# A windowed-attention block with an MLP: other orders in the first batch, in the MLP's sends and around the rounding copy, and two heads joined in three VectorE operations

**Profile.** One profiled execution on the slowest core, in us unless ns is written; L12 is line 12 of the kernel. 1 busy time (PEld: TensorE's weight loads), 2 busy tenths in 40 slices (PEclk: granted clock), 3 DMA queues, 4 the chain that ended last, 5 costly groups with the idle time before them and its releaser, 6 DMA issues.

```text
span 4987.7 us, 289241 instructions
## 1 busy us (share of the span) xinstructions
PE 4775.3 (96%) x109308; PEld 3917.1 (79%) x109308; DVE 4086.5 (82%) x8754; ACT 3930.3 (79%) x8309; POOL 3912.2 (78%) x4457
## 2 busy tenths in 40 slices
PE   5899999999999999999999999999999999999999
PEld 4687787878878788787877878778787877878877
DVE  6787878878788887878878788787887878888787
ACT  5787878778787777878778787787877878777787
POOL 5786868868688786878868788686886868878687
PEclk9899999999999999999999999999999999999999
DMA  4343343433434344353433434334343343534334
GB/s 125 96 143 115 111 154 102 152 106 121 142 100 161 101 128 128 102 166 101 134 119 105 162 99 145 112 111 154 102 152 100 125 138 98 166 100 127 125 106 163
DMA packets 374740, 622.61 MB, mean 125 GB/s; under 512 B 38761, under 2 KB 241226, under 8 KB 374282
## 3 DMA queue, kind: packets, MB, share of 16 engines
q1 hardware_dynamic: 372720, 618.28, 39.8%
q10 hardware_dynamic: 1562, 0.50, 0.0%
HBM read 310.35 MB, written 308.28 MB: 124 GB/s over the span
## 4 chain that ended last, share of the span: by engine, by line
PE 25%; POOL 18%; issue 15%; DVE 14%; ACT 10%; DMA 8%; SPq 6%; DVEq 3%; ACTq 0%; POOLq 0%
PE psum L734 10%; PE psum L720 10%; POOL probs L391 7%; POOL hT_lower L398 5%; DVE normed L1067 4%; DMA h_raw_odd<-turned_rows 4%; SPq L276 4%; DVE stats L961 3%; ACT normed L779 3%; POOL rstd L430 3%; DVE normed L1060 3%; DMA turned_rows<-probs 2%; DMA h_raw_even<-turned_rows 2%; ACT probs L819 2%; ACT hT_upper L790 2%
## 5 line engine op out<-in xcount | busy, mean ns | idle before, releaser
L779 ACT ACTIVATE normed<-stream,shift,rstd 128x96 f32 (+1 forms) x2176 | 811.0, 461 | 277.5 <-DVE probs L1008 266.2
L391 POOL TENSOR_TENSOR probs<-probs,prob_inv 128x512 f32<-128x512 f32 x771 | 783.0, 1043 | 294.1 <-DVE prob_inv L1038 293.8
L430 POOL TENSOR_TENSOR rstd<-variance,minus_half 128x16 f32<-128x16 f32 (+1 forms) x265 | 795.7, 3003 | 20.7
L808 ACT ACTIVATE gelu_odd<-psum 128x512 f32<-128x512 f32 x768 | 419.0, 599 | 480.0 <-PE psum L658 477.4
L961 DVE BATCH_NORM_STATS2 stats<-stream 128x6 f32 (+2 forms) x4224 | 719.0, 244 | 19.4 <-issue 11.4
L1030 DVE TENSOR_REDUCE prob_sum<-probs 128x8 f32<-128x512 f32 x771 | 522.8, 678 | 191.6 <-ACT probs L819 190.1
L398 POOL TENSOR_TENSOR hT_lower<-h_raw_odd,hT_upper 96x512 fp32r<-96x512 f32 x258 | 331.7, 1286 | 404.4 <-ACT hT_upper L790 392.7
L734 PEld LDWEIGHTS psum<-w_w,gelu_odd 128*64 128x64 f32 x12288 | 511.3, 137 | 59.6 <-issue 59.6
L1022 DVE TENSOR_TENSOR probs<-psum,row_max 128x512 f32<-128x512 f32 x771 | 533.3, 692 | 26.6
L1015 DVE TENSOR_REDUCE row_max<-psum 128x8 f32<-128x512 f32 x771 | 526.9, 683 | 30.7 <-PE psum L645 20.1
L734 PEld LDWEIGHTS psum<-w_w,gelu_even 128*64 128x64 f32 x12288 | 511.2, 137 | 48.3 <-issue 48.3
(11 more groups left out here) (100 smaller groups left out, 11490.4 us busy)
## 6 DMA issues: line engine op xcount, KB each, us to landing
turned_rows<-probs SPq DMA_DIRECT2D x416, 384.0 KB, 2.4
h_raw_odd<-turned_rows SPq DMA_DIRECT2D x242, 384.0 KB, 3.9
stream<-in_x SPq DMA_DIRECT2D x272, 192.0 KB, 3.5
h_raw_even<-turned_rows SPq DMA_DIRECT2D x130, 384.0 KB, 3.6
out<-stream SPq DMA_DIRECT2D x256, 192.0 KB
stream<-in_x SPq DMA_DIRECT2D x272, 180.0 KB
out<-stream SPq DMA_DIRECT2D x256, 180.0 KB
oT<-turned_rows SPq DMA_DIRECT2D x112, 384.0 KB, 3.5
```

What stands on the lines that cost most here:

```text
L391: nc.gpsimd.tensor_tensor(block_h, block_h, inv, ALU.mult).then_inc(probs_ready, 1)
L430: nc.gpsimd.tensor_tensor(flat(rstd), variance[:, 0:n], minus_half[:, 0:n], ALU.pow)\
L779: last = nc.scalar.activation(normed1[:, t, :], stream[:, slot, t * C:(t + 1) * C], ACT.Identity, bias=shift1[:, index, t:t + 1], scale=rs ...
```

**Old kernel.**

| what | value |
|---|---|
| time, median of 3 runs | 4981.71 us (4978.55 to 4986.31) |
| the profiled execution | 4989.5 us, span 4987.7 us |
| busy: TensorE matmul / VectorE / ScalarE / GpSimd | 96% / 82% / 79% / 78% of the span |
| first batch, two transposes of `normed1` one step apart | start at 175.05 and 188.63 us |
| first batch, 150 to 200 us | TensorE busy 41.42, ScalarE 38.94, VectorE 39.31 of 50 us; granted clock 0.88 |
| first batch, around 176 us: send issued, fetch issued, `hT_upper` starts | 176.12, 176.67, 180.87 us |
| first batch, start: first send issued, first fetch issued, first `hT_upper` starts | 23.25, 29.29, 34.27 us |
| later batch, first maxima of two steps, with statistics of the next batch | 2587.42 and 2597.59 us |
| the same, first and second step of the batch | 2546.80 and 2556.60 us |
| one MLP stage, quarters of 34 us from 2405 us | TensorE busy 33.90, 33.58, 33.02, 32.54 us; clock 1.00 |

**Computes.**

```python
xs = jnp.roll(x, shift=(-4, -4), axis=(1, 2))
win = xs.reshape(4, 32, 8, 32, 8, 96).transpose(0, 1, 3, 2, 4, 5).reshape(-1, 64, 96)
h = _ln(win, ln1_g, ln1_b)
q = jnp.einsum('ntc,chd->nthd', h, wq) + bq      # k and v alike
scores = jnp.einsum('nqhd,nkhd->nhqk', q, k) * (1.0 / np.sqrt(32))
attn = jax.nn.softmax(scores, axis=-1)
o = jnp.einsum('nhqk,nkhd->nqhd', attn, v)
win = win + jnp.einsum('nqhd,hdc->nqc', o, wo) + bo
h2 = _ln(win, ln2_g, ln2_b)
win = win + jax.nn.gelu(h2 @ w1 + b1, approximate=False) @ w2 + b2
# back to (4, 256, 256, 96) and rolled by (4, 4)
```

**Patch.** The edits are of four kinds. (1) Head 2 gets PSUM bank 5 and head 1 bank 4, so that heads 1 and 2 lie in neighbouring banks in order; VectorE takes head 0 alone, then one maximum and one difference over heads 1 and 2 (1024 elements a partition), and the sums over heads 0 and 1 together and head 2 alone. Semaphore counts go from three to two per unit, so the exponentials of heads 1 and 2 both wait for the joined difference. (2) On ScalarE the exponential of head 1 goes ahead of the rounding copy `hT_upper`. (3) In the MLP, SyncE sends the normalised unit to DRAM (`send_h1`) ahead of the second part of the store. (4) In the first batch, SyncE fetches unit s+3 ahead of sending unit s+4, loads four units first instead of six and then one or two a step; VectorE clears rows, sets constants and turns the first unit at other places, and each step's `first_statistics` comes after the attention add.

```diff
@@ -146,7 +146,7 @@
 
-        S_BANKS = (1, 5, 4)
+        S_BANKS = (1, 4, 5)
         PT_BANKS = (2, 7, 3)
...
@@ -323,10 +324,10 @@
                     fetch_late(batch + i + 4, n)
+                    if i >= 2:
+                        send_h1(batch + BATCH + i + 1, turned1_late)
                     if i % 2:
                         store(batch_row + i // 2, 1, slice(3, 6))
-                    if i >= 2:
-                        send_h1(batch + BATCH + i + 1, turned1_late)
                 for i in range(BATCH - 4, BATCH):
@@ -336,18 +337,17 @@
 
-            for n in range(6):
+            loaded = 4
+            for n in range(loaded):
                 load_unit(n)
             for s in range(-5, BATCH):
-                if -1 <= s + 3 and 0 <= s + 4 <= BATCH + 2:
-                    send_h1(s + 4, turned1_early)
                 if s >= -3:
                     fetch_h1(s + 3, (s + 3) % 2)
-                if s < 0:
-                    load_unit(2 * s + 16)
-                    load_unit(2 * s + 17)
-                else:
-                    load_unit(s + 16)
+                if 0 <= s + 4 <= BATCH + 2:
+                    send_h1(s + 4, turned1_early)
+                for n in range(loaded, min(loaded + (2 if -2 <= s < 5 else 1), SLOTS)):
+                    load_unit(n)
+                    loaded = n + 1
                 if s in (7, 9, 13):
@@ -495,7 +495,7 @@
                 calls = iter(range(FIRST_CALLS))
-                pool.wait_ge(consts_set, 5)
+                pool.wait_ge(half_set, 1)
                 finish1(next(calls), 0, 0, 1)
...
@@ -618,7 +618,7 @@
                     if g == 0:
-                        need(shift_done, HEADS * (u - 1) + 2)
+                        need(shift_done, 2 * u)
                     else:
@@ -634,7 +634,7 @@
                 need(v_copied, 2 * u + 1)
-                need(shift_done, HEADS * u)
+                need(shift_done, 2 * u)
                 for quad in range(QUADS):
...
@@ -814,7 +814,7 @@
             def exps(u, buffer, h):
-                act.wait_ge(shift_done, HEADS * u + h + 1)
+                act.wait_ge(shift_done, 2 * u + min(h, 1) + 1)
                 block_p = probs[:, buffer, h, :, :]
@@ -839,9 +839,9 @@
                     copy_qk(front, 1)
-                copy_hT_upper(u + 3, 1 - half, 0)
                 if not absent(middle):
                     exps(middle, 1 - half, 1)
+                copy_hT_upper(u + 3, 1 - half, 0)
                 if not absent(back):
@@ -886,9 +886,8 @@
             act.sem_inc(gelu_done, GELU_AHEAD)
-            act.wait_ge(rows_cleared, 6)
+            act.wait_ge(rows_cleared, 3)
             act.dma_start(wo_w[ONES:ONES + 1, :], bo.rearrange("(a n) -> a n", a=1)).then_inc(weights_in, 16)
-            act.wait_ge(consts_set, 5)
 
@@ -940,12 +939,13 @@
 
-            nc.vector.memset(minus_half[:, :], -0.5).then_inc(consts_set, 1)
-            for rows in (qkv_w[C:P, :, :], wo_w[C:P, :], w1_w[C:P, :], h_raw[0][C:P, :], h_raw[1][C:P, :], oT[C:P, :]):
+            nc.vector.memset(minus_half[:, :], -0.5).then_inc(half_set, 1)
+
+            def clear(rows):
                 nc.vector.memset(rows, 0.0).then_inc(rows_cleared, 1)
-            dve.wait_ge(rows_cleared, 6)
-            for t in (*h_raw, oT):
-                nc.vector.memset(t[ONES:ONES + 1, :], 1.0).then_inc(consts_set, 1)
+
+            for rows in (qkv_w[C:P, :, :], wo_w[C:P, :], w1_w[C:P, :]):
+                clear(rows)
 
@@ -970,16 +970,32 @@
             dve.sem_inc(attn_added, 1)
-            for n in range(3):
-                first_statistics(n)
+            first_statistics(0)
+            clear(oT[C:P, :])
+            first_statistics(1)
+            for t in h_raw:
+                clear(t[C:P, :])
+            dve.wait_ge(rows_cleared, 6)
+            for t in (oT, *h_raw):
+                nc.vector.memset(t[ONES:ONES + 1, :], 1.0).then_inc(consts_set, 1)
+            first_statistics(2)
             dve.wait_ge(weights_in, 16 * (N_WEIGHT_DMAS + 1))
...
                 .then_inc(weights_ready, 1)
+            def turn_h1(u, turned):
+                if not (isinstance(u, int) and u == 0):
+                    wait_apart(dve, h1_left, 16 * u)
+                dve.wait_ge(ln1_ready, u + 1)
+                nc.vector.transpose(
+                    turned.rearrange("p (b w t r) -> p t b w r", b=CBLOCKS, t=TILES, r=4),
+                    normed1[:, :, :].rearrange("p t (b w r) -> p t b w r", b=CBLOCKS, r=4)).then_inc(h1_turned, 1)
+
+            turn_h1(0, turned1_early)
             dve.wait_ge(bias_folded, 1)
-            dve.wait_ge(consts_set, 5)
+            dve.wait_ge(consts_set, 4)
 
@@ -1001,38 +1017,32 @@
 
-            def turn_h1(u, turned):
-                if not (isinstance(u, int) and u == 0):
-                    wait_apart(dve, h1_left, 16 * u)
-                dve.wait_ge(ln1_ready, u + 1)
-                nc.vector.transpose(
-                    turned.rearrange("p (b w t r) -> p t b w r", b=CBLOCKS, t=TILES, r=4),
-                    normed1[:, :, :].rearrange("p t (b w r) -> p t b w r", b=CBLOCKS, r=4)).then_inc(h1_turned, 1)
-
-            def maxima(u, h):
-                if h == 0:
+            def scored(first, heads):
+                return psum[:, S_BANKS[first]:S_BANKS[first] + heads, :].rearrange("p h (t k) -> p h t k", k=WT)
+
+            def maxima(u, first, heads):
+                if first == 0:
                     dve.wait_ge(scores_done, u + 1)
-                nc.vector.tensor_reduce(
-                    row_max[:, h, :], psum[:, S_BANKS[h], :].rearrange("p (t k) -> p t k", k=WT),
-                    AXIS.X, ALU.max).then_inc(max_step, 1)
-
-            def shift(u, buffer, h):
-
-                dve.wait_ge(max_step, HEADS * u + h + 1)
+                nc.vector.tensor_reduce(row_max[:, first:first + heads, :], scored(first, heads),
+                                        AXIS.X, ALU.max).then_inc(max_step, 1)
+
+            def shift(u, buffer, first, heads):
+
+                dve.wait_ge(max_step, 2 * u + min(first, 1) + 1)
                 nc.vector.tensor_tensor(
-                    probs[:, buffer, h, :, :], psum[:, S_BANKS[h], :].rearrange("p (t k) -> p t k", k=WT),
-                    row_max[:, h, :].unsqueeze(2).to_broadcast((P, TILES, WT)),
+                    probs[:, buffer, first:first + heads, :, :], scored(first, heads),
+                    row_max[:, first:first + heads, :].unsqueeze(3).to_broadcast((P, heads, TILES, WT)),
                     ALU.subtract).then_inc(shift_done, 1)
 
-            def sums(u, buffer, h):
-
-                dve.wait_ge(exp_done, HEADS * u + h + 1)
-                nc.vector.tensor_reduce(prob_sum[:, h, :], probs[:, buffer, h, :, :],
+            def sums(u, buffer, first, heads):
+
+                dve.wait_ge(exp_done, HEADS * u + first + heads)
+                nc.vector.tensor_reduce(prob_sum[:, first:first + heads, :], probs[:, buffer, first:first + heads, :, :],
                                         AXIS.X, ALU.add).then_inc(sum_step, 1)
...
 
-                dve.wait_ge(sum_step, HEADS * (u + 1))
+                dve.wait_ge(sum_step, 2 * (u + 1))
                 if not (isinstance(u, int) and u == 0):
@@ -1094,15 +1104,14 @@
                 if not absent(middle):
-                    for h in range(HEADS):
-                        maxima(middle, h)
-                        shift(middle, 1 - half, h)
-                    sums(middle, 1 - half, 0)
-                    sums(middle, 1 - half, 1)
+                    for first, heads in ((0, 1), (1, 2)):
+                        maxima(middle, first, heads)
+                        shift(middle, 1 - half, first, heads)
+                    sums(middle, 1 - half, 0, 2)
                 if not (isinstance(index, int) and index < 1):
...
                 if not absent(middle):
-                    sums(middle, 1 - half, 2)
+                    sums(middle, 1 - half, 2, 1)
                     invert_sums(middle)
@@ -1113,15 +1122,14 @@
                     if s >= -AHEAD:
-                        extra = [lambda: first_statistics(s + 8)] if s + 8 < BATCH + AHEAD + 1 else []
-                        attention_step(s, s % 2, s, extra)
-                    else:
+                        attention_step(s, s % 2, s)
+                    if s + 8 < BATCH + AHEAD + 1:
                         first_statistics(s + 8)
-                    if s == -4:
+                    if -5 < s < BATCH + AHEAD - 5:
+                        turn_h1(s + 5, turned1_early)
+                    if s == -3:
                         for halves in h2T:
                             constant_rows(*halves)
-                    if s + 5 < BATCH + AHEAD:
-                        turn_h1(s + 5, turned1_early)
                     if s in (6, 8, 12):
```

More of the change, by code:

```diff
@@ L161, in swin_block @@
         consts_set = sem("consts_set")
+        half_set = sem("half_set")
         passed = sem("passed")
@@ L588, in _ @@
```

(4 more changed lines are left out.)

**Effect.** Faster: a run takes 1.6% less time than it did.

The changed kernel takes 4901.4 us (4900.0 to 4903.39, 4 runs) against 4981.78 us before: a ratio of 0.9838, 95% interval 0.9821 to 0.9855, or 80.4 us less. The forecast was 4944 us in a range of 4912 to 4970: the right direction, but less than half of the gain, and outside the range.

The account below looks back on a forecast made before the run. Three limits: the first batch by a loop of about 13.6 us a step, later attention by VectorE in some steps, the MLP by TensorE. 4981.7 - 19 - 5 + 10 - 24 = about 4944 us, range 4912 to 4970.

Parts of the forecast that it names:

- Later attention stages: forecast a loss of 10 us: In 15 later attention stages, joined operations start a step's last sum about 0.1 us later: a loss of 10 us.
- MLP stages: forecast 24 us: In 16 MLP stages, sending before the second store cuts queue time in every second unit: 1.5 us each, 24 us.
- First batch: forecast 24 us: First batch: fetch ahead of the send saves net 1.1 us over 17 steps, about 19 us; earlier start some 5 us.
- The start was booked at 5 us: First batch's start: four loads ahead of the first send instead of six bring it forward by some 5 us.
- The strongest way to the other side, 5030 us,: Joined difference delays ScalarE's copies 0.3 us every step, MLP returns nothing: 72 us against 24 us, about 5030 us.

**Why the direction was right and the size was not.**

**The main cause.** Three orders bring the gain, and the joined operations, which give the change its name, take some of it back. The largest is one line of ScalarE: with head 1's exponential ahead of the rounding copy `hT_upper`, and nothing else changed, the kernel before went from 4984.2 to 4921.1 us (-63 us). With that line put back in the changed kernel, the time went from 4901.4 to 5007.3 us (+106 us), which is slower than before the change. The fetch ahead of the send in the first batch alone gave -36 us, the MLP's send ahead of the second store alone -18 us. The joined maximum, difference and sum alone cost +81 us.

Means over the 15 attention stages behind the first batch and the 15 MLP stages ahead of the last; the last two columns are waits in one attention stage, of VectorE's sums for the exponentials and of GpSimd's product for the reciprocal of the sums:

| kernel | time, us | first MLP starts | attention stage | MLP stage | sums' waits | GpSimd's waits |
|---|---|---|---|---|---|---|
| before | 4981.8 | 280.15 | 169.15 | 134.96 | 10.8 | 17.4 |
| whole change | 4901.4 | 248.78 | 168.20 | 132.30 | 14.1 | 14.4 |
| only the exponential ahead | 4921.1 | 270.31 | 165.29 | 134.75 | 1.9 | 11.5 |
| only the joined operations | 5065.5 | 279.84 | 173.89 | 135.31 | 25.1 | 22.7 |
| whole change, sums of heads 0 and 1 apart | 4870.8 | 249.16 | 166.15 | 132.51 | 4.3 | 11.0 |

The sums' waits alone do not order the kernels: the changed kernel has more of them than the kernel before and a shorter stage, with 4.2 us less work for VectorE in each (138.8 against 143.0 us busy). GpSimd's waits do better. The last sum of a step releases the reciprocal, and this releases GpSimd's product, which TensorE's transposes of the probabilities wait for. Before the change:

```profile
2595.34 3.05 POOL L391 TENSOR_TENSOR probs<-probs,prob_inv 128x512 f32<-128x512 f32 x3 [1.42 <-DVE prob_inv L1038]
```

Where GpSimd waits about 11 us a stage the stage takes 165.3 and 166.2 us, at 14.4 us it takes 168.2, at 17.4 us 169.2 and at 22.7 us 173.9 us. GpSimd's instructions also have the largest share of the chain in the later attention stages, before (about 36%) and after (about 52%); VectorE's have 5%. How much of a wait is paid differs from step to step. With only the exponential ahead, the last sum of the fourth step came 0.33 us earlier and the step got 0.33 us shorter; in the fourteenth it came 0.65 us earlier and the step got 0.05 us shorter (means of the 15 stages). ScalarE works in the order of its program; an exponential behind a copy that nobody needs yet is late by about 0.52 us, the distance from one start to the next. This agrees with the Trainium skill, "Perfetto Trace Analysis", section "Tensor Engine Instruction (MATMUL, LD_WEIGHTS)", which says of the execution queues of ScalarE and VectorE that they are strictly first in, first out.

**Later attention stages: forecast a loss of 10 us, measured a gain of 14 us in the two traces, and 10 us at the least. This is the step that failed, by its sign.** It is about half of the 50 us that the forecast sum was short of the traces. The prediction laid the joined operations and the new ScalarE order together into one sum, found the last sum of a step 0.1 us later, and booked that as a loss. For the step that it read this is right: 6.92 us after the first maximum, 6.83 us before. It missed two things. First, it was the net of two large terms, -3.85 us a stage for the order and, beside the order, +2.91 us for the join (168.20 - 165.29), and the prediction did not price them apart. Second, it took one step for all. In the first eight steps of a stage the last sum came 0.05 us later (6.92 against 6.87 us after the first maximum, means of 15 stages), but in the ninth to the fifteenth 0.30 us earlier (7.19 against 7.49 us). In one stage before the change the second sum of VectorE waited 0.90 to 1.34 us from the eleventh to the fifteenth step; in three of them the rounding copy had waited 0.43 to 0.68 us for its fetch with head 1's exponential behind it. The first eight steps took the same before and after (81.15 and 81.21 us), and from the ninth to the sixteenth it was 73.08 before and 72.22 us after: nearly all of the gain lies in the steps that were not looked at.

**MLP stages: forecast 24 us, measured 40 us in 15 stages and 2 us in the last.** The mechanism holds: the send of the next batch's unit stood behind a store, VectorE waited for it, and TensorE ran dry late in the stage. The term was mis-sized. It booked 1.5 us a stage; the order alone gives about 2.2 us in a usual stage, the whole change 2.65 us. In the four quarters of a stage TensorE had been busy for 133.04 of 136 us, and in the changed kernel it was busy for 135.12 us (34.00, 34.00, 33.97 and 33.15): 2.1 of the 2.96 us that were lacking came back, where 1.5 us were booked. Part of the gain hangs on the attention part as well: with only the rounding copy put back ahead, the MLP stages grew from 132.30 to 133.89 us. How the one stage hands this to the other wasn't settled.

**First batch: forecast 24 us, measured 31.4 us.** The mechanism holds: the fetches had 31% of the chain from 50 to 280 us before, and none of it in the changed kernel. The forecast was 1.1 us net a step, 2.0 us less waiting for the fetch and 0.9 us of new waiting for the joined difference. In the mean of the last 14 steps the fetch ahead alone gave 2.0 us (13.97 to 11.94 us) and the whole change 1.3 us (12.65 us), so 0.7 us were taken back and not 0.9 us. The new wait is there, 0.79 us of idle time of ScalarE in a step; with the rounding copy put back into it most steps took 11.94 instead of 12.46 us. The step of 13.58 us that the prediction went by was one of the shortest, so that the net from it, 1.1 us to the 12.46 us of most steps, matches the forecast by luck. The start was booked at 5 us for the four loads ahead of the first send; the first `hT_upper` came from 34.27 to 26.76 us, 7.5 us earlier. Of these 1.9 us come with the fetch ahead alone (32.34 us); how the rest is shared between the loads and the work of VectorE that was moved wasn't taken apart.

**The strongest way to the other side, 5030 us,** was that the joined difference holds up ScalarE's copies in every step. With the joined operations alone the kernel did take 5065.5 us. What the trace shows there is idle time of VectorE ahead of the joined sum, 25.1 us of such waits a stage instead of 10.8 us; whether ScalarE's copies cost something of their own wasn't taken apart. The new order of ScalarE kept the whole change away from that.

**What to carry to other kernels.**

Joining two small operations into one saves a fixed cost per instruction and makes the first result as late as the last. Here the saving was 0.15 us by the instructions' own durations (two of 0.68 us against one of 1.22 us), and only 0.05 us for two sums that ran back to back (1.27 us together). So look at who waits for the first half, and count the idle time on both sides before joining. Where an engine works in program order, list for every operation how soon its result is needed; one copy moved behind an exponential that two other engines wait for, one after the other, was worth more than all the work saved. When a change has several parts that act on the same wait, price each alone, on more than one step of the stage, before adding them.

**What the runs showed of the hardware.**

VectorE takes 0.69 us for 512 float32 elements a partition out of PSUM, 0.944 us for 768 over two banks and 1.22 us for 1024 over two banks. That is 0.98 and 1.04 ns for each element more, so crossing a bank costs nothing that shows. The Trainium skill, "VectorE: DVE Perf Modes", section "The TRN2 errata — SBUF-src ops pay a fixed extra latency per instruction", has (N + 151) / 0.96 ns for a float32 add, which makes an estimate of 1224 ns for 1024. The trace has 1225 ns for the joined difference out of PSUM and agrees.

What I had not expected is how much a wait of half a microsecond in one step costs: 8.9 us less waiting of the sums in a stage (10.8 to 1.9 us) made the stage 3.85 us shorter, and 14.3 us more of it (25.1 us) made it 4.74 us longer, although VectorE had less work there (137.6 instead of 143.0 us busy).

TensorE's granted clock fell where TensorE had to wait. In the first batch before the change it waited in a step 2.2 us for ScalarE's copies `oT`, and the clock was 0.84 from 100 to 150 us; with the fetch ahead alone it was 1.00 there. In a later MLP stage in which it had waited 1.7 and 2.4 us for lower halves from GpSimd, the clock was 0.95 in 34 us, and 1.00 in the other three quarters of this stage.
